# Making the next image's front among the transposed scores, with plain F32 token products, in a one-core vision layer

## The chip, the cores and the metric

The kernel runs on one NeuronCore of a Trainium2 chip. The metric is device time in microseconds (us) of one execution; before the change three executions took 276.03, 276.23 and 277.03 us.

## What is computed

One transformer layer over B = 4 images. Each image has 256 tokens (patches of 8x8x5 = 320 values), and the width is D = 256. Cut to what matters, the reference is:

```python
h = norm(patches(x) @ W_tok) * gamma                      # tokens
z = norm(h); zn = norm(z) * ln_w + ln_b
q, k, v = split(zn @ W_qkv + b_qkv)                       # 16 heads of 16
h1 = h + z + (softmax(q k^T / 4) v) @ W_proj + b_proj
x2 = norm(h1)
p = softmax(x2 @ router_w); two best of 8 experts per token
out = h1 + sum_e p_e * (gelu(x2 @ w_in[e] + b_in[e]) @ w_out[e] + b_out[e])
```

All experts are computed for all tokens, and their gates are zero where they are not chosen. The inputs are float32.

## The kernel before

Every engine has a queue written out by hand, with semaphores between them. TensorE (PE), VectorE (DVE), ScalarE (ACT), GpSimd (POOL) and SyncE (SP, which issues most transfers) each run through a loop over t = 0 to 4. In stage t the attention of image t is computed, and around it the experts of image t-1 (`layer1(t-1, e)`, `layer2(t-1, e)`, e from 0 to 7). In t = 1 and t = 2 (`front`) the front of image t+1 is made as well: `tok` (token product), `first_norm` and `second_norm` (VectorE, with `norm_factors` on GpSimd), `zn_transposes`, `znT_out` (ScalarE), `zn_split` (VectorE), `qk_product` 0 and 1 with `qk_out` and `pieces`, `v_product` with `v_out`. The fronts of images 0 and 1 are made ahead of the loop and in t = 0.

Products in float32 precision are made of split operands. An F32 operand is cut into a high part in the type F32R (one matmul record in the trace) and the rest; a product is then three F32R matmuls, hi*hi, lo*hi and hi*lo (`three`). The token product has 2 halves of tokens x 3 pieces of the patch features x 3 = 18 matmuls of 256 columns. A product of 256 features has 12.

Attention in stage t, in TensorE's order: `scores(t, h)` for 16 heads into the banks `ps_s`, whose maxima VectorE takes (`head_max`, L735). `max_piece` cuts the maxima into three bf16 pieces (L745 to L753), `max_transposes` turns them (L1077), ScalarE copies them into `m_row`, and a transfer puts them into rows of `q_st`, once for heads 0 to 7 (in the scores) and once for heads 8 to 15 (after the first pair of transposed scores). `scores_t(t, h)` (L1093) makes the transposed scores less the maxima into the two banks `ps_t`; ScalarE takes their `exp` (L484); `scores_t` of head h+2 waits for exp h. `pv` (L1109) weighs v in four groups of four heads. Then `o_out` (ScalarE), `o_transposes` (L1119), `normalise` (VectorE), `on_transposes` (L1126), `oT_high`, `oT_low`, `projection`, `attn_out` (sum, moments, `rsqrt` on GpSimd, x2 at L634), `x2_transposes` (L1144), `x2T_high`, `x2T_low` (L821), `router` (in L983, operands x2T and wa), `logits_transposes`, and on VectorE `gates`. The next image's `head_max` stand behind `gates` in VectorE's queue.

PSUM has 8 banks. `ps_x` takes, for images 2 and 3, the tokens, the zn transposes, both q,k products and v, one after another, and the transposes of the maxima of all images. ScalarE keeps one function table: Exp for the exps, Gelu for the experts, with a load between (L469). `layer1` of expert e waits for the gelu of expert e-2, which reads the same bank.

Of the kernel before, what the change touches and what calls it, by code (L numbers as in the profile page):

```python
# [37 lines left out]
P = 128  # L38
# [16 lines left out]
def build(nc, xT, w_tok, w_attn, w_in, w_out, columns, row_params, b_out, out):  # L55
    with ExitStack() as ctx:
# [26 lines left out]
        wt_hi, wt_lo = sb("wt_hi", [KF, NF, D], F32R), sb("wt_lo", [KF, NF, D], F32R)  # L83
# [20 lines left out]
        wt_raw = stage_o[0:KF, 0:NF * D].rearrange("p (f n) -> p f n", f=NF)  # L104
# [13 lines left out]
        x_raw = sb("x_raw", [KF, NF, N])  # L118
        x_hi = sb("x_hi", [KF, NF, N], F32R)
        x_lo = sb("x_lo", [KF, NF, N], F32R)  # L120
# [41 lines left out]
        d_x = sem("d_x")  # L162
# [5 lines left out]
        dve_own, s_xlo, s_wt, s_wa = sem("dve_own"), sem("s_xlo"), sem("s_wt"), sem("s_wa")  # L168
        s_half = sem("s_half")
# [51 lines left out]

        def ps_pv(b, i):

            return (ps_s if b else ps_l1)[i]
# [19 lines left out]
        def _(sp):  # L244
            def load_x(b):

                if b >= 1:
                    sp.wait_ge(s_xlo, b)
                sp.dma_start(x_raw[:], xT[:, :, b * N:(b + 1) * N]).then_inc(d_x, 16)
# [24 lines left out]
            sp.wait_ge(s_wt, 1)  # L274
            sp.dma_start(wo_raw, w_out).then_inc(d_wo, 16)
            load_x(2)
            stack(0)
            for t in range(B + 1):
# [5 lines left out]
                if t + 3 < B:  # L284
                    load_x(t + 3)
# [140 lines left out]
        def _(act):  # L426
            act.dma_start(wt_raw, w_tok).then_inc(d_wt, 16)
# [43 lines left out]
            def max_rows_out(b, hh):  # L471
                k = 2 * b + hh
                act.wait_ge(s_mT, k + 1)
                if k >= 1:
                    act.wait_ge(d_m[(k - 1) % 2], 16 * ((k - 1) // 2 + 1))
                act.activation(m_row[:], ps_x[0:3 * H // 2, 0:N], ACT.Copy).then_inc(s_mrow, 1)
# [79 lines left out]
            for t in range(B + 1):  # L556
# [22 lines left out]
                if now:  # L579
                    for h in range(H):  # L580
                        exp(t, h)
                        if h == (1 if t else 3):
                            max_rows_out(t, 1)

                if moe and now:
                    load_table(ACT.Gelu_apprx_tanh)
                if now:
                    o_out(t)
                if moe:
                    gelu(t - 1, 4)  # L590
                if front:
                    znT_out(t + 1)
# [4 lines left out]
                if front:  # L597
                    qk_out(t + 1, 0)
                if moe:
                    gelu(t - 1, 6)  # L600
                if front:
                    qk_out(t + 1, 1)
# [12 lines left out]
        def _(dve):  # L615
# [21 lines left out]

            def split_x(b):
                dve.wait_ge(d_x, 16 * (b + 1))
                if b >= 1:  # L640
                    dve.wait_ge(s_tok, b)
                link(dve.tensor_copy(x_hi[:], x_raw[:]))
                dve.tensor_tensor(x_lo[:], x_raw[:], x_hi[:].bitcast(F32), ALU.subtract).then_inc(s_xlo, 1)
# [216 lines left out]
            dve.wait_ge(d_wt, 16)  # L860
            dve.tensor_copy(wt_hi[:], wt_raw[:]).then_inc(s_half, 1)
            dve.wait_ge(d_x, 16)
            dve.tensor_copy(x_hi[:], x_raw[:]).then_inc(s_half, 1)
            dve.wait_ge(s_half, 2)
            dve.tensor_tensor(wt_lo[:], wt_raw[:], wt_hi[:].bitcast(F32), ALU.subtract).then_inc(s_wt, 1)
            dve.tensor_tensor(x_lo[:], x_raw[:], x_hi[:].bitcast(F32), ALU.subtract).then_inc(s_xlo, 1)
# [8 lines left out]
            split_x(1)  # L875
# [7 lines left out]
            for t in range(B + 1):  # L883
# [48 lines left out]
                if t + 2 < B:  # L932
                    split_x(t + 2)

                if t == 0:
                    v_out(1)
                if now:
# [3 lines left out]
                if front:  # L941
                    zn_split(t + 1)
                if now:
                    oT_low(t)
                if moe:
                    add_expert(t - 1, 4)
                if now:

                    attn_out(t, (lambda b=t + 1: pieces(b, 0)) if front else (lambda: head_max(1, 0)) if t == 0 else None)
# [4 lines left out]
                if front:  # L954
                    pieces(t + 1, 1)
# [7 lines left out]
                if front:  # L963
                    v_out(t + 1)
# [14 lines left out]
        def _(pe):  # L979
# [9 lines left out]
            def tok(b):  # L989
                if b == 0:  # L990
                    pe.wait_ge(s_half, 2)
                else:
                    pe.wait_ge(s_xlo, b + 1)
                if b >= 2:
                    pe.wait_ge(s_mrow, 2 * b)
                for tt in range(NT):
                    c = slice(tt * P, (tt + 1) * P)
                    for i, (x, w) in enumerate(((x_hi, wt_hi), (x_hi, wt_lo), (x_lo, wt_hi))):
                        if b == 0 and tt == 0 and i == 1:
                            pe.wait_ge(s_wt, 1)  # L1000
                        if b == 0 and tt == 0 and i == 2:
                            pe.wait_ge(s_xlo, 1)
                        for c3 in range(NF):
                            mm = pe.matmul(half(ps_tok(b), tt), x[:, c3, c], w[:, c3, :],  # L1004
                                           start=(i + c3 == 0), stop=(i == 2 and c3 == NF - 1))
# [59 lines left out]
            def max_transposes(b, hh):  # L1065
# [4 lines left out]
                if hh == 1:  # L1070
                    pe.wait_ge(s_mrow, 2 * b + 1)
                elif b < 2:
                    pe.wait_ge(s_qkf, 3 * b + 1)
                else:
                    pe.wait_ge(s_vaug, b + 1)
                for tt in range(NT):
                    mm = pe.matmul(ps_x[0:3 * H // 2, tt * P:(tt + 1) * P],  # L1077
# [152 lines left out]
            for t in range(B + 1):  # L1230
# [44 lines left out]
                heads(14)  # L1275

                if moe and not now:
                    layer2(t - 1, 2)
                if now:
                    for pair in range(H // 2):  # L1280
# [8 lines left out]
                        if pair == 1 and front:  # L1289
                            tok(t + 1)  # L1290
# [130 lines left out]
```

## Time and profile before

| | |
|---|---|
| median of 3 executions | 276.23 us (276.03 to 277.03) |
| profiled execution, its own time | 276.03 us |
| span of its profile | 273.9 us |
| TensorE matmuls | 218.9 us busy, 80% of the span |
| VectorE | 168.2 us, 61% |
| ScalarE | 143.1 us, 52% |
| GpSimd | 104.7 us, 38% |
| mean granted TensorE clock | 0.894 |

Busy time counts every record, and matmuls overlap in the array, so the distance from one start to the next says more about a matmul's price than its own duration. The granted clock is a share of TensorE's full speed: 1.00 is 2.4 GHz, 0.50 is 1.2 GHz. The chain is the work that ended last, followed back from the last instruction; each step of it was waited for by the next.

### The profile page before, as it was taken

Reading aid. Unit: us, or ns where it says so; the run is one execution under the profiler, and the core shown is the slowest. Engines: PE = TensorE matmul, PEld = TensorE weight load, DVE = VectorE, ACT = ScalarE, POOL = GpSimd, SP = SyncE. Lnnn points to the kernel's source line nnn. Section 1 sums busy time; section 2 is a strip of 40 time slices with the busy share of each in tenths; the row PEclk is TensorE's granted clock in tenths of the full one; section 3 lists DMA queues with packets and bytes.
Section 4 is the critical chain, followed back from the end, with each engine's and each line's share of the span. In section 5 each row is a group of like instructions: output and inputs, shape, how many; then the busy total and the mean of one; then the engine's idle time right before and its main releaser. Section 6 shows DMA issues by size and latency. Waiting matters only on the chain.

```text
span 273.9 us, 4609 instructions
## 1 busy us (share of the span) xinstructions
PE 218.9 (80%) x1696; PEld 178.2 (65%) x1696; DVE 168.2 (61%) x396; ACT 143.1 (52%) x275; POOL 104.7 (38%) x98
## 2 busy tenths in 40 slices
PE   0617447569757899999899979998999699889996
PEld 0517422155535788659786875697868457779995
DVE  1584988958645875526979755069797402646324
ACT  1203921325302638596575566875655777358352
POOL 6027399980000325263415333534154201413340
PEclk9965955558965899999999999999999999979999
DMA  7694800000450000000431000005210000001001
GB/s 203 237 424 175 228 5 0 2 2 0 112 172 0 0 4 0 7 0 2 135 97 38 3 4 0 2 1 151 81 38 5 2 2 0 0 2 38 4 0 38
DMA packets 10237, 15.18 MB, mean 55 GB/s; under 512 B 1040, under 2 KB 9496, under 8 KB 9832
## 3 DMA queue, kind: packets, MB, share of 16 engines
q1 hardware_dynamic: 9640, 13.68, 15.2%
q10 hardware_dynamic: 432, 0.83, 1.2%
q0 software_dynamic: 144, 0.39, 0.5%
q8 instruction: 13, 0.21, 0.3%
q14 instruction: 8, 0.07, 0.1%
HBM read 7.45 MB, written 1.05 MB: 31 GB/s over the span
## 4 chain that ended last, share of the span: by engine, by line
PE 57%; DVE 20%; ACT 7%; issue 7%; DMA 4%; POOL 2%; SPq 1%; ACTq 0%; DVEq 0%; POOLq 0%
PE bank L983 21%; PE bank L1214 8%; PE bank L1109 6%; DVE neg_max L735 5%; PE bank L1061 4%; PE bank L1093 4%; PE bank L1220 4%; PE bank L1004 3%; DMA x_raw<-xT_dram 2%; ACT stage_i L484 2%; DVE m_rem L749 2%; PE bank L1175 2%; DMA q_st<-piece 2%; ACT L469 1%; DVE stats L626 1%
## 5 line engine op out<-in xcount | busy, mean ns | idle before, releaser
L341 POOL TENSOR_TENSOR g_lo<-stage_o,g_hi 128x512 fp32r<-128x512 f32 x31 | 40.6, 1311 | 86.3 <-ACT g_hi L532 58.5
L484 ACT ACTIVATE stage_i<-bank 128x512 f32<-128x512 f32 x64 | 34.6, 593 | 22.9 <-PE bank L1093 22.9
L735 DVE TENSOR_REDUCE neg_max<-bank 128x2 f32<-128x512 f32 x64 | 41.6, 684 | 5.9 <-PE bank L1061 5.3
L983 PE MATMUL bank<-x2T_hi,wi_hi 128*128 128x256 f32 x128 | 38.3, 300 | 0.0
L983 PE MATMUL bank<-x2T_lo,wi_hi 128*128 128x256 f32 x128 | 36.7, 287 | 0.0
L983 PE MATMUL bank<-x2T_hi,wi_lo 128*128 128x256 f32 x128 | 36.6, 286 | 0.0
L1061 PE MATMUL bank<-k_st,q_st 96*128 96x256 bf16 x128 | 26.0, 322 | 11.4 <-DVE neg_max L735 6.1
L526 ACT ACTIVATE stage_o<-bank,cols 128x256 f32<-128x256 f32 x64 | 26.8, 473 | 9.2 <-PE bank L983 9.0
L765 DVE SCALAR_TENSOR_TENSOR stage_o<-bank,gate,stage_o 128x256 f32<-128x256 f32 x46 | 20.1, 477 | 14.2 <-PE bank L1220 14.2
L1214 PE MATMUL bank<-wo_hi,g_hi 128*128 128x256 f32 x128 | 27.6, 297 | 0.4 <-DVE stage_o L765 0.4
L1093 PE MATMUL bank<-q_st,k_st 99*128 99x256 bf16 x128 | 22.9, 294 | 5.2 <-ACT stage_i L484 3.8
L1220 PE MATMUL bank<-wo_hi,g_lo 128*128 128x256 f32 x128 | 25.9, 284 | 0.0
L1214 PE MATMUL bank<-wo_lo,g_hi 128*128 128x256 f32 x128 | 25.7, 283 | 0.0
L983 PEld LDWEIGHTS bank<-x2T_hi,wi_hi 128*128 128x128 f32 x128 | 24.7, 193 | 0.5
L983 PEld LDWEIGHTS bank<-x2T_lo,wi_hi 128*128 128x128 f32 x128 | 24.7, 193 | 0.0
L983 PEld LDWEIGHTS bank<-x2T_hi,wi_lo 128*128 128x128 f32 x128 | 24.7, 193 | 0.0
L1061 PEld LDWEIGHTS bank<-k_st,q_st 96*128 96x128 bf16 x128 | 10.3, 108 | 22.1 <-DVE neg_max L735 13.0
L532 ACT ACTIVATE g_hi<-stage_o 128x512 fp32r<-128x512 f32 x32 | 20.3, 634 | 4.1 <-PE bank L1220 3.2
L1214 PEld LDWEIGHTS bank<-wo_hi,g_hi 128*128 128x128 f32 x128 | 19.7, 191 | 2.7 <-issue 2.4
L1093 PEld LDWEIGHTS bank<-q_st,k_st 99*128 99x128 bf16 x128 | 9.5, 102 | 17.1 <-ACT stage_i L484 11.8
L1220 PEld LDWEIGHTS bank<-wo_hi,g_lo 128*128 128x128 f32 x128 | 19.9, 191 | 0.0
L1214 PEld LDWEIGHTS bank<-wo_lo,g_hi 128*128 128x128 f32 x128 | 19.9, 191 | 0.0
(137 smaller groups left out, 451.3 us busy)
## 6 DMA issues: line engine op xcount, KB each, us to landing
q_st<-piece SPq DMA_DIRECT2D x24, 128.0 KB, 2.3
k_st<-piece SPq DMA_DIRECT2D x21, 128.0 KB, 2.3
stage_i<-w_in_dram SPq DMA_DIRECT2D x1, 2048.0 KB, 8.9
stage_o<-w_out_dram SPq DMA_DIRECT2D x1, 2048.0 KB, 13.6
x_raw<-xT_dram SPq DMA_DIRECT2D x4, 336.0 KB, 3.6
stage_a<-w_attn_dram SPq DMA_DIRECT2D x1, 1032.0 KB, 8.6
out_dram<-stage_o SPq DMA_DIRECT2D x3, 256.0 KB, 2.2
rowp<-row_params_dram ACTq DMA_DIRECT2D x1, 384.0 KB, 6.2
```

Source lines behind the costliest of these rows:

```text
L341: pool.tensor_tensor(g_lo[e % 2][:], g[e % 2][:], g_hi[e % 2][:].bitcast(F32), ALU.subtract).then_inc(s_glo, 1)
L484: act.activation(probs[:, h % (2 * G), :, :], both(ps_t[h % 2]), ACT.Exp, scale=SCALE).then_inc(s_exp, 1)
L526: last = act.activation(g[e % 2][:, hc, :], half(ps_hidden(b, e), hc), ACT.Gelu_apprx_tanh, bias=bin_[:, e, hc:hc + 1])
L532: act.activation(g_hi[e % 2][:], g[e % 2][:], ACT.Copy).then_inc(s_ghi, 1)
L735: dve.tensor_reduce(neg_max[:, :, h], both(ps_s[h % 2]), AX, ALU.max, negate=True).then_inc(s_max, 1)
L765: ins = dve.scalar_tensor_tensor(out=a[:, tt, :], in0=half(ps_expert(b, e), tt), scalar=gate[b % 2][:, tt, e:e + 1], in1=a[:, tt, :], op0= ...
L983: mm = pe.matmul(o, w, x, start=(i == 0), stop=(i == len(pairs) - 1))
L1061: mm = pe.matmul(half(ps_s[h % 2], tt), q_st[0:MROW, h, tt * P:(tt + 1) * P], k_st[0:MROW, h, :], start=True, stop=True)
L1093: mm = pe.matmul(half(ps_t[h % 2], tt), k_st[0:KSC, h, tt * P:(tt + 1) * P], q_st[0:KSC, h, :], start=True, stop=True)
L1109: mm = pe.matmul(ps_pv(b, gr // 2)[32 * j:32 * j + 32, (gr % 2) * N:(gr % 2 + 1) * N], v_aug[:, tt, h, :], probs[:, h % (2 * G), tt, :], s ...
L1214: pe.matmul(o, g_hi[e % 2][:, hc, t_], w[:, e, hc, :], start=(i == 0), stop=False)
L1220: mm = pe.matmul(o, g_lo[e % 2][:, hc, t_], wo_hi[:, e, hc, :], start=False, stop=(hc == NC - 1))
```

## The change

Three things change together.

- Tokens are plain F32 products: `wt` and `xs` are used as loaded, 6 matmuls per image for 18. The splits of x and of W_tok on VectorE are gone (`split_x` and four operations at the start). The patches of all four images have a place of their own in `xs` and are loaded at the start, with no waits.
- The front of image t+1 stands earlier in t = 1 and t = 2. On TensorE, `tok` is ahead of the transposed scores, `zn_transposes` after their fifth pair, `qk_product` 0 behind the eighth, `qk_product` 1 behind the last `pv`, `v_product` ahead of the projection. On ScalarE, `znT_out` stands after exp 10, `qk_out` 0 after exp 15, `qk_out` 1 after `o_out`. On VectorE, `zn_split` and `pieces` 0 stand ahead of `normalise`, `pieces` 1 ahead of `oT_low`, `v_out` behind it.
- The transposes of the maxima of images 1 (second half), 2 and 3 go into `ps_t[1]` and `ps_s[1]` instead of `ps_x`.

```diff
+        def ps_max(b, hh):
+
+            return ps_x if 2 * b + hh <= 2 else (ps_t, ps_s)[hh][1]
...
             sp.dma_start(stage_i[:], w_in).then_inc(d_wi, 16)
-            sp.wait_ge(s_wt, 1)
             sp.dma_start(wo_raw, w_out).then_inc(d_wo, 16)
             load_x(2)
+            load_x(3)
...
                         exp(t, h)
                         if h == (1 if t else 3):
                             max_rows_out(t, 1)
+                        if front and h == 10:
+                            znT_out(t + 1)
+                        if front and h == 15:
+                            qk_out(t + 1, 0)
...
                 if t == 0:
                     v_out(1)
+                if front:
+                    zn_split(t + 1)
+                    pieces(t + 1, 0)
                 if now:
                     normalise(t)
                 if moe:
                     add_expert(t - 1, 3)
                 if front:
-                    zn_split(t + 1)
+                    pieces(t + 1, 1)
                 if now:
                     oT_low(t)
+                if front:
+                    v_out(t + 1)
...
+                for tt in range(NT):
+                    at_ = b * N + tt * P
+                    for c3 in range(NF):
+                        mm = pe.matmul(half(ps_tok(b), tt), xs[:, c3, at_:at_ + P], wt[:, c3, :],
+                                       start=(c3 == 0), stop=(c3 == NF - 1))
                 mm.then_inc(s_tok, 1)
...
                 heads(14)
+                if front:
+                    tok(t + 1)
...
                             max_transposes(t, 1)
                         if pair == 0 and moe:
                             layer1(t - 1, 4)
-                        if pair == 1 and front:
-                            tok(t + 1)
                         if pair in (2, 4) and t == 0:
                             qk_product(1, (2, 4).index(pair))
                         if pair == 4 and moe:
                             layer1(t - 1, 5)
+                        if pair == 4 and front:
+                            zn_transposes(t + 1)
+                        if pair == 7 and front:
+                            qk_product(t + 1, 0)
                         if pair in (3, 5, 7):
                             pv(t, pair // 2 - 1)
                     pv(t, G - 1)
                     if t == 0:
                         v_product(1)
+                if front:
+                    qk_product(t + 1, 1)
...
                     o_transposes(t)
+                if moe:
+                    layer1(t - 1, 6)
+                if now:
+                    on_transposes(t)
                 if front:
-                    zn_transposes(t + 1)
-                if moe:
-                    layer1(t - 1, 6)
-                if now:
-                    on_transposes(t)
+                    v_product(t + 1)
                 if moe:
                     layer2(t - 1, 4)
-                if front:
-                    qk_product(t + 1, 0)
                 if now:
                     projection(t)
```

TensorE's queue in t = 2, at the second pair of transposed scores (L1093 writes them) and the tokens of image 3 (L1004), before the change:

```order
L1093 MATMUL bank<-q_st,k_st 128x256
L1004 MATMUL bank<-wt_hi,x_hi 128x256 [waits s_mrow,s_xlo]
L1004 MATMUL bank<-wt_hi,x_hi 128x256 x2
L1004 MATMUL bank<-wt_lo,x_hi 128x256 x3
L1004 MATMUL bank<-wt_hi,x_lo 128x256 x3
L1004 MATMUL bank<-wt_hi,x_hi 128x256 x3
L1004 MATMUL bank<-wt_lo,x_hi 128x256 x3
L1004 MATMUL bank<-wt_hi,x_lo 128x256 x3
L1093 MATMUL bank<-q_st,k_st 128x256 [waits s_exp]
```

The changed kernel at the end of the plain scores (L1038 writes them), with the tokens (L981) and the first transposed pair (L1070):

```order
L1038 MATMUL bank<-k_st,q_st 128x256 [waits s_max]
L1038 MATMUL bank<-k_st,q_st 128x256
L981 MATMUL bank<-wt,xs 128x256 [waits s_vaug,d_x3]
L981 MATMUL bank<-wt,xs 128x256 x5
L1070 MATMUL bank<-q_st,k_st 128x256 [waits s_exp,s_accini,d_m0]
```

The tokens went from behind the second transposed pair to ahead of the first, and 18 matmuls became 6; their wait for the split of x became one for the load.

ScalarE's queue in t = 2, from the exps of heads 2 to 15 on (L484), before the change; L493 is `o_out`, L526 and L532 are the gelu of expert 4 and its high part, L440 is `znT_out`:

```order
L484 ACTIVATE stage_i<-bank 128x512 [waits s_pv,s_ST] x14
L469 ACT_TABLE_LOAD
L469 ACTIVATE warm<-nhalf 128x1 [waits s_warm]
L493 ACTIVATE stage_o<-bank 128x512 [waits s_onTp,s_pv]
L493 ACTIVATE stage_o<-bank 128x512
L526 ACTIVATE stage_o<-bank,cols 128x256 [waits s_glo,s_l1]
L526 ACTIVATE stage_o<-bank,cols 128x256
L532 ACTIVATE g_hi<-stage_o 128x512 [waits s_l2,s_gelu]
L440 ACTIVATE znT<-bank,cols 128x256 [waits s_znhi,s_znlo,s_znTp]
L441 ACTIVATE znT<-bank,cols 128x256
```

The same place in the changed kernel, where L481 is the exp, L437 `znT_out`, L449 and L453 `qk_out`, L490 `o_out`:

```order
L481 ACTIVATE stage_i<-bank 128x512 [waits s_pv,s_ST] x9
L437 ACTIVATE znT<-bank,cols 128x256 [waits s_znhi,s_znlo,s_znTp]
L438 ACTIVATE znT<-bank,cols 128x256
L481 ACTIVATE stage_i<-bank 128x512 [waits s_pv,s_ST] x5
L449 ACTIVATE piece<-bank,cols 128x256 [waits s_rem0,d_stack,s_qkp]
L449 ACTIVATE piece<-bank,cols 128x256
L453 ACTIVATE stage_a<-bank,cols 128x256 x2
L466 ACT_TABLE_LOAD
L466 ACTIVATE warm<-nhalf 128x1 [waits s_warm]
L490 ACTIVATE stage_o<-bank 128x512 [waits s_onTp,s_pv]
L490 ACTIVATE stage_o<-bank 128x512
L449 ACTIVATE piece<-bank,cols 128x256 [waits s_rem1,d_stack,s_qkp]
```

`znT_out` now stands between exp 10 and exp 11, the first `qk_out` between the exps and the table load, and the second between `o_out` and the gelu of expert 4.

## Rows read from the trace of the kernel before

**Rows 1.** Timeline of TensorE, t=2: start us, us, engine line op, [idle before <-releaser]

```profile
157.01 0.61 PE L1093 MATMUL bank<-q_st,k_st 99*128 99x256 bf16 x4 [0.21 <-DMA q_st<-m_row]
...
160.63 0.28 PE L1077 MATMUL bank<-ident_b,m_piece 128*24 128x128 bf16 x2 [1.60 <-DVE m_piece L753]
...
189.72 0.55 PE L1144 MATMUL bank<-cols,x 128*128 128x128 f32 x3 [1.18 <-DVE x L634]
```

**Rows 2.** Chain that ended last, t=2: start us, us, what

```profile
162.99 2.12 PE bank L1004 x18
...
173.24 1.86 PE bank L1109 x32
...
176.72 0.87 PE bank L1119 x8
...
190.37 1.43 PE bank L983 x12
```

**Rows 3.** Timeline of ScalarE, t=2

```profile
159.80 1.06 ACT L484 ACTIVATE stage_i<-bank 128x512 f32<-128x512 f32 x2
...
162.80 1.08 ACT L484 ACTIVATE stage_i<-bank 128x512 f32<-128x512 f32 x2 [1.48 <-PE bank L1093]
...
168.28 1.09 ACT L484 ACTIVATE stage_i<-bank 128x512 f32<-128x512 f32 x2 [0.73 <-PE bank L1093]
...
170.16 1.08 ACT L484 ACTIVATE stage_i<-bank 128x512 f32<-128x512 f32 x2 [0.80 <-PE bank L1093]
...
171.71 2.17 ACT L484 ACTIVATE stage_i<-bank 128x512 f32<-128x512 f32 x4 [0.46 <-PE bank L1093]
...
173.89 1.28 ACT L469 ACT_TABLE_LOAD   x1
...
176.25 0.84 ACT L526 ACTIVATE stage_o<-bank,cols 128x256 f32<-128x256 f32 x2
...
178.06 0.57 ACT L440 ACTIVATE znT<-bank,cols 128x256 f32<-128x256 f32 x1 [0.31 <-PE bank L1014]
...
182.85 0.84 ACT L452 ACTIVATE piece<-bank,cols 128x256 bf16<-128x256 f32 x2 [0.92 <-PE bank L983]
```

**Rows 4.** Timeline of TensorE and ScalarE, starts in t=1, routers of t=1, t=2

```profile
103.94 0.61 PE L1093 MATMUL bank<-q_st,k_st 99*128 99x256 bf16 x4
...
107.06 1.06 ACT L484 ACTIVATE stage_i<-bank 128x512 f32<-128x512 f32 x2
...
138.81 0.28 PE L983 MATMUL bank<-x2T_hi,wa_hi 128*128 128x256 f32 x1
...
193.06 0.28 PE L983 MATMUL bank<-x2T_hi,wa_hi 128*128 128x256 f32 x1
```

**Rows 5.** The plain F32 product of b_out: its group by shape, its timeline in t=2

```profile
L1175 PE MATMUL bank<-bo,stage_o 8*128 8x256 f32 x16 | 4.5, 400 | 0.1
...
147.32 1.13 PE L1175 MATMUL bank<-bo,stage_o 8*128 8x256 f32 x4
```

**Rows 6.** Chain that ended last, start of the program

```profile
7.32 0.57 DVE x_hi L863
...
7.93 4.81 PE bank L1004 x18
```

**Rows 7.** Timeline of TensorE and VectorE, t=3, projection's end to x2's transposes

```profile
235.31 0.40 PE L1214 MATMUL bank<-wo_hi,g_hi 128*128 128x256 f32 x2
...
238.29 1.67 DVE L634 TENSOR_SCALAR x<-stage_o,mv_h,rstd 128x256 f32<-128x256 f32 x2 [0.82 <-POOL rstd L332]
...
240.02 0.66 PE L1144 MATMUL bank<-cols,x 128*128 128x128 f32 x4 [1.71 <-DVE x L634]
...
241.34 0.69 DVE L821 TENSOR_TENSOR x2T_lo<-bank,x2T_hi 128x512 fp32r<-128x512 f32 x1 [0.59 <-ACT x2T_hi L506]
```

**Rows 8.** Stretches, t=3: us, busy us of PE, PEld, DVE, ACT, POOL, PEclk, DMA

```profile
238.00:240.00 2.00, 0.31 (x3) 0.10 (x1) 1.71 (x3) 0.00 (x0) 1.49 (x2) 1.00 0.00 0
...
242.00:243.00 1.00, 1.00 (x7) 1.00 (x6) 0.03 (x1) 0.67 (x2) 0.16 (x1) 0.50 0.06 16
```

More of the change, by code:

```diff
@@ L82, in build @@
         warm = sb("warm", [P, 1])
-        wt_hi, wt_lo = sb("wt_hi", [KF, NF, D], F32R), sb("wt_lo", [KF, NF, D], F32R)
+        wt = sb("wt", [KF, NF, D])
         stage_a = sb("stage_a", [P, NC * (4 * P + 2 * D + E)])
@@ L115, in build @@
         o_n = oT[:, 0:NT, :]
-        x_raw = sb("x_raw", [KF, NF, N])
-        x_hi = sb("x_hi", [KF, NF, N], F32R)
-        x_lo = sb("x_lo", [KF, NF, N], F32R)
+        xs = sb("xs", [KF, NF, B * N])
         stats = sb("stats", [P, NT, 6])
@@ L159, in build @@
         g_hi, g_lo = ([sb(f"g_{n}{i}", [P, NC, N], F32R) for i in range(2)] for n in ("hi", "lo"))
-        d_x = sem("d_x")
+        d_x = [sem(f"d_x{b}") for b in range(B)]
         d_wt, d_wa, d_wi, d_wo, d_out = sem("d_wt"), sem("d_wa"), sem("d_wi"), sem("d_wo"), sem("d_out")
@@ L426, in _ @@
         def _(act):
[L427 removed]
+            act.dma_start(wt[:], w_tok).then_inc(d_wt, 16)
             act.dma_start(rowp[:], row_params.partition_broadcast(P)).then_inc(d_rowp, 16)
@@ L636, in normed @@
                 return ins
[L638 to L643, printed above, removed]
             def wa_low(cols_, chunk):
@@ L858, in first_acc @@
                 dve.tensor_tensor(acc[b % 2][:], both(ps_t[0]), acc[b % 2][:], ALU.add).then_inc(s_accini, 1)
[L860 to L866, printed above, removed]
             link(dve.memset(wa_hi[:, :, OR + E:OR + P].bitcast(F32), 0.0))
@@ L947, in _ @@
                 if now:
-                    attn_out(t, (lambda b=t + 1: pieces(b, 0)) if front else (lambda: head_max(1, 0)) if t == 0 else None)
+                    attn_out(t, (lambda: head_max(1, 0)) if t == 0 else None)
                 if t == 0:
@@ L953, in _ @@
                     add_expert(t - 1, 5)
-                if front:
-                    pieces(t + 1, 1)
                 if now:
@@ L990, in tok @@
                 if b == 0:
-                    pe.wait_ge(s_half, 2)
-                else:
-                    pe.wait_ge(s_xlo, b + 1)
+                    pe.wait_ge(d_wt, 16)
+                pe.wait_ge(d_x[b], 16)
                 if b >= 2:
-                    pe.wait_ge(s_mrow, 2 * b)
+                    pe.wait_ge(s_vaug, b)
+                if b == 2:
+                    pe.wait_ge(s_mrow, 3)
                 for tt in range(NT):
[L997 to L1005, printed above, removed]
+                    at_ = b * N + tt * P
+                    for c3 in range(NF):
+                        mm = pe.matmul(half(ps_tok(b), tt), xs[:, c3, at_:at_ + P], wt[:, c3, :],
+                                       start=(c3 == 0), stop=(c3 == NF - 1))
                 mm.then_inc(s_tok, 1)
@@ L1069, in max_transposes @@
                     pe.wait_ge(s_identb, 1)
[L1070 to L1075, printed above, removed]
+                if b + hh == 0:
+                    pe.wait_ge(s_qkf, 1)
+                elif b == 0:
+                    pe.wait_ge(s_mrow, 1)
+                elif 2 * b + hh == 2:
+                    pe.wait_ge(s_qkf, 4)
                 for tt in range(NT):
-                    mm = pe.matmul(ps_x[0:3 * H // 2, tt * P:(tt + 1) * P],
+                    mm = pe.matmul(ps_max(b, hh)[0:3 * H // 2, tt * P:(tt + 1) * P],
                                    m_piece[hh][:, tt, :, :].rearrange("p r h -> p (r h)"), ident_b[:],
@@ L1299, in _ @@
                         v_product(1)
+                if front:
+                    qk_product(t + 1, 1)
                 if moe and not now:
```

31 lines of the change are left out of this document (6 added, 25 removed).

## The prediction

> **What bounds the kernel now.** I read the page's busy shares first (the table above: TensorE far ahead of the others). A share is a mean over stages, so then, for t=2, the timeline of TensorE and what ended its waits: 1.60 us ahead of the second transposes of maxima, on VectorE's pieces of them, and 1.18 us on x2 ahead of x2's transposes [rows 1]. Between them the chain has products back to back [rows 2], and ScalarE's timeline shows how the sixteen exps run: 0.54 us each, with pauses where TensorE puts other work between two pairs [rows 3]. So a middle stage (t=1 or t=2, about 54.25 us apart by their router products at 138.81 and 193.06 [rows 4]) is bound by TensorE's order, and by ScalarE while the exps run. The last part of a stage hangs on one string: projection, norm, x2's transposes, router, gates, and only then the next image's maxima on VectorE. I price the change on that string: how much later does the router of each stage start?
>
> **Token products.** Before, 18 products of 256 columns with one record each: 2.12 us at full clock [rows 2]. After, 6 plain F32 products. The trace has plain F32 only in b_out's product: two programmed products stand as four records, 400 ns each on the mean and 1.13 us from the first start to the last end [rows 5]. So a programmed product is two records, and six are twelve. Lower bound: 12 records at twice the F32R pitch (2.12/18 = 0.118): 12 x 0.22 = 2.6 us. The upper one is b_out's own 1.06 us for two (its 1.13 less the overlap of the last record with what follows), times three: 3.2 us. I take 2.8, nearer the lower, because in a row of six the end is paid once. So each token product costs TensorE +0.7 us, not less (bounds +0.5 and +1.1). The Trainium skill, "FP8 and Floating Point Precision", section on TensorE's precision, says that true FP32 takes four passes through the array; by that it would be 24 passes for 18, 2.83 us, an estimate from the page, and the sum would stay as it is by the rows' 2.8.
>
> **Start.** VectorE's split of the patches goes: x_hi is made from 7.32 on, TensorE starts at 7.93 and runs 4.81 us [rows 6], 0.27 a product, over twice the later pitch. After, TensorE starts at about 7.4; 12 records at twice 0.22 us, less the fixed part, 0.43, are 5.1, with an end of 0.2: done at 12.7, as before (7.93 + 4.81 = 12.74). Sum 0; bounds -0.4 (no end) and +1.0 (b_out's rate doubled: 6.4 us). The later splits (two operations on VectorE for each image) and the token product of image 1 lie beside longer work: costed at 0, cover being VectorE's pieces of image 0 and its waits for TensorE. The loads issued at once stand behind x(0) and the attention weights in SyncE's queue, and w_in and w_out are first touched by ScalarE long after both have landed: 0.
>
> **Middle stage t=2, step by step.** *Scores to exps.* Scores end at 156.8 (the first transposed pair starts at 157.01 after 0.21 of waiting [rows 1]). Tokens move here: 156.8 + 2.8 = 159.6. First pair, exp 0 at 160.0 (before 159.80 [rows 3], it was ScalarE's table load that held it). Layer 2 of expert 2, 1.5; the maxima's transposes, 0.2 (their pieces are ready now, so the 1.60 us wait is filled: this is the change's gain); layer 1 of expert 4, 1.5; second pair at 163.25, exp 2 at 163.7 against 162.80. Behind it no tokens stand any more, so exps 2 to 7 run through to 166.95; 0.7 for the first pv before exp 8; then layer 1 of expert 5, 1.88 as from 168.28 to 170.16, and the new zn transposes, 0.42: exp 10 at 169.95. Here ScalarE takes znT (0.57 and as much again less their overlap [rows 3], 1.03) and goes on with exps 11 to 15: last exp ends at 174.2, against 171.71 + 2.17 = 173.88. Net +0.3: the wait that was filled is paid back by znT and the longer tokens.
>
> *After the exps.* Transposed scores of head 15 wait for exp 13, so TensorE is through with them at 173.5. Then the first q,k product, 1.43 (12 matmuls as in [rows 2]): 174.95. pv groups 2 and 3, 1.86: 176.8. Second q,k product 178.25 (it waits for ScalarE's reading of the shared bank, until 176.65, no loss). Layer 2 of expert 3: 179.75; oT's transposes 0.87: 180.65. ScalarE meanwhile: q,k out 1.57 (0.84, and the same for the f32 copy, less overlap [rows 3]) from 175.1, table 1.4: 178.05, o_out 1.05: 179.1, the second q,k out: 180.7, gelu of expert 4, 0.84: 181.5. Layer 1 of expert 6 needs that gelu's bank, so TensorE stands for 0.9 us, where before gelu 4 began at 176.25, right after o_out, and nothing waited. Then 183.0; on-transposes 183.4; the v product, now ahead of the projection, 184.85; layer 2 of expert 4, 186.35; projection 187.8. VectorE has oT_low by 185.3, so it does not hold the projection.
>
> *Projection to router.* With two expert products behind the projection, t=3 of before has exactly this order: projection ends at 235.31, x2's transposes start 4.7 us later, at 240.02, after 1.71 us of waiting, x2 itself taking 1.67 us for two [rows 7]. x2_lo ends at 241.34 + 0.69, 2.0 us after the transposes' start. So transposes at 192.5 and router at 194.5. Before: 193.06 [rows 4]. **t=2 costs +1.45 us.** The v and second q,k products no longer fill TensorE's wait for the norm, that is what is late next.
>
> **Middle stage t=1.** The same, but here VectorE's pieces were ready in time and nothing is filled. Tokens start at 103.94 where the first pair was [rows 4]: 106.75; exp 0 at 107.2 (107.06 before); exp 2 at 110.8. The pattern of t=2, moved back by 54.25, has exp 2 at 109.45, so t=1 is 1.35 later than it throughout: **+2.8 us**.
>
> **After that.** Stack transfers of q and k can start about 7 us earlier, but no reader gains: the next image's first maxima run on VectorE behind the gates, which hang on the router. Costed at 0, cover: router to gates. VectorE's queue: pieces of image t+1 now stand ahead of oT_low and normalise, done at 178.4 and 184.55, each before its successor's input or need. Maxima's transposes in other banks: 0. Sum 0 + 2.8 + 1.45 = 4.25. Against the profiled execution's own 276.03 (span 273.9 and 2.1 around it; the median of the three is 276.23, 0.2 more) this gives 280.3; I say 280.4.
>
> **Rivals.**
> *A. The clock falls.* After the same wait in t=3, 238 to 240 us with 0.31 busy, the granted clock is 0.50 in 242 to 243 [rows 8], so 1.2 GHz instead of 2.4. It meets some 12 of the 18 matmuls up to the router's end, 0.11 more each: 1.3 us. After the waits of 1.60 and 1.18 us [rows 1] it did not fall. The new stages have 0.9 and 1.8 us of waiting within ten. One fall gives 281.6, two 282.9. The Trainium skill ("TensorE: Matmul & The Clock Gate", Part 1) says the same in kind: activity lifts the throttle and idling brings it back.
> *B. The holes do not come.* If ScalarE reaches gelu 4 in time (q,k out and the table load overlapping better) and x2 takes 0.75 instead of 1.67 because GpSimd's g_lo lies elsewhere, 0.9 + 0.9 come off each stage: 280.3 - 3.6 = 276.7, no change.
> *C. Faster.* It decides if what is moved into the exps hides there wholly: tokens behind gelu 3 and the table load (which end at 107.06 in t=1, 3.1 us after tokens could start) and znT in ScalarE's pauses, 0.46 to 1.48 us [rows 3], so that the last exp is no later, and behind it TensorE runs without a hole. Then each stage saves its old wait of 1.18 us and 0.35 of zn transposes: 276.0 - 3.1 = 272.9. For it: those pauses exist. Against: the pauses are TensorE's own work, which is not removed, and between exps 0 and 2 stand two expert products, 3 us, over 1.1 us of exps.
> *D. Plain F32 at b_out's rate, cold at the start:* +0.4 in each middle stage and +1.0 at the start: 282.1.
>
> **How the numbers follow.** Forecast (279 to 281.3) 0.45; A 0.28; D 0.07; B 0.10; C 0.10. Own range of the forecast: 279 to 281.3. The range leaves out C and what lies above A's double fall: 276.5 to 282.9. No change can be told within 0.5%, 1.4 us (274.9 to 277.6): faster is C, 0.10; same is B, 0.10; slower is the rest, 0.80.
>
> **What the profile after would show.** Token products 2.6 to 3.2 us in the middle stages. Wait of TensorE for maxima's pieces in t=2 gone, and none in t=1 to lose. znT between exps. Router of t=1 at about 141.6, of t=2 at about 197.3 (193.06 + 4.25). Waits of 0.9 us ahead of layer 1 of expert 6 (for gelu 4) and 1.8 ahead of x2's transposes. Wrong if the projection starts less than 12 us behind the last exp, if x2's transposes wait for less than 1.2 us, or if t=0 moves by more than 1 us.

## The result: 280.3 us, 1.4% slower

Four executions of the changed kernel took 279.20, 279.46, 281.19 and 281.21 us (median 280.32), the kernel before beside them 276.21: a ratio of 1.0141 (95% interval 1.0089 to 1.0193). The forecast was 280.4. The profiled execution took 279.46 us, with a span of 277.3 and a mean granted clock of 0.902. All ratios in this document are of fast executions alone; one that took over 1.5% more than the fastest of its kernel counts as slow.

The tokens, as the chain of work that ended last shows them in t=1 (start us, us, what), between the last product of the scores' part and the first transposed pair:

```profile
101.55 1.44 PE bank L964 x12
102.98 2.59 PE bank L981 x12
105.57 0.44 PE bank L1070 x4
```

Twelve records for 6 programmed products, 2.59 us, where 18 records took 2.12 [rows 2]: +0.47 us for an image. TensorE's timeline of the changed kernel, in the order of t=1, t=2 and t=3: the waits, and the first product of each router.

```profile
127.10 0.39 PE L964 MATMUL bank<-x2T_hi,wi_hi 128*128 128x256 f32 x1 [0.56 <-ACT stage_o L523]
138.07 0.33 PE L1121 MATMUL bank<-cols,x 128*128 128x128 f32 x1 [1.72 <-DVE x L631]
140.44 0.28 PE L964 MATMUL bank<-x2T_hi,wa_hi 128*128 128x256 f32 x1
...
182.56 0.39 PE L964 MATMUL bank<-x2T_hi,wi_hi 128*128 128x256 f32 x1 [0.56 <-ACT stage_o L523]
193.53 0.33 PE L1121 MATMUL bank<-cols,x 128*128 128x128 f32 x1 [1.72 <-DVE x L631]
195.90 0.28 PE L964 MATMUL bank<-x2T_hi,wa_hi 128*128 128x256 f32 x1
...
247.22 0.28 PE L964 MATMUL bank<-x2T_hi,wa_hi 128*128 128x256 f32 x1
```

Both new waits are there: the first for gelu 4 (L523), the second for x2 (L631), where 1.18 us stood in t=2 [rows 1]. The wait of 1.60 us for the maxima's pieces [rows 1] is gone. The routers tell where the time went (first product of each, us; those of before in t=1 and t=2 are [rows 4]):

| | t=0 | t=1 | t=2 | t=3 | end of span |
|---|---|---|---|---|---|
| before | 85.86 | 138.81 | 193.06 | 243.10 | 273.9 |
| after | 84.86 | 140.44 | 195.90 | 247.22 | 277.3 |
| difference gained in this stretch | -1.00 | +2.63 | +1.21 | +1.28 | -0.72 |

The waits of TensorE that the timeline lists between one router and the next add up to 3.83 us before and 5.59 after in t=1 (+1.76), and to 4.79 and 4.76 in t=2 (-0.03). With +0.47 for the tokens that is 2.2 of the 2.63 and 0.4 of the 1.21. The rest lies in distances too short to be listed as waits, part of it at the transposed scores: four of their records take 0.61 us where they run freely and 0.88 where they wait for an exp, and in t=2 the timeline has two such rows of 0.88 before and three after. In t=2 the wait that was filled (1.60) paid for the two that came. In t=1 there was none to fill.

ScalarE's timeline after, t=2, exps (L481) and znT (L437, L438):

```profile
165.00 3.25 ACT L481 ACTIVATE stage_i<-bank 128x512 f32<-128x512 f32 x6 [1.48 <-PE bank L1070]
168.98 1.08 ACT L481 ACTIVATE stage_i<-bank 128x512 f32<-128x512 f32 x2 [0.73 <-PE bank L1070]
171.29 0.60 ACT L481 ACTIVATE stage_i<-bank 128x512 f32<-128x512 f32 x1 [1.22 <-PE bank L1070]
171.78 0.56 ACT L437 ACTIVATE znT<-bank,cols 128x256 f32<-128x256 f32 x1
172.23 0.57 ACT L438 ACTIVATE znT<-bank,cols 128x256 f32<-128x256 f32 x1
172.68 2.77 ACT L481 ACTIVATE stage_i<-bank 128x512 f32<-128x512 f32 x5
```

znT stands between exp 10 and exp 11, and TensorE's own work keeps ScalarE waiting ahead of exps 2, 8 and 10, as before [rows 3]. The pause ahead of exp 12 (0.46) is gone. The last exp ends 35.0 us behind the router ahead of it (175.45 - 140.44), where it was 35.1 before (173.88 - 138.81): the forecast +0.3 did not show. So all of t=2's loss lies behind the exps: from the last exp to the router it is 20.45 us after (195.90 - 175.45) and 19.18 before (193.06 - 173.88).

In t=3 no instruction was moved (the transposes of the maxima alone write other banks), and it grew by 1.28 us. The stretches there (us, busy us of PE, PEld, DVE, ACT, POOL, then the granted clock, DMA):

```profile
202.00:204.00 2.00, 1.70 (x12) 0.77 (x11) 2.00 (x5) 2.00 (x5) 1.30 (x2) 1.00 0.00 0
204.00:206.00 2.00, 1.91 (x11) 1.27 (x12) 1.97 (x5) 0.66 (x2) 2.00 (x2) 1.00 0.00 0
206.00:208.00 2.00, 2.00 (x12) 2.00 (x12) 1.64 (x4) 0.00 (x0) 0.42 (x1) 0.54 0.39 131
208.00:210.00 2.00, 2.00 (x13) 1.72 (x12) 1.02 (x2) 0.84 (x2) 0.56 (x1) 0.61 0.00 0
```

The shares of 0.54 and 0.61 make about 3.4 us at 0.50, so 1.2 GHz, while TensorE was busy, after stretches with 1.70 and 1.91 us of work in 2.00. Before the change the fall lay at 242 us and after [rows 8]; the changed kernel has none there, though its wait ahead of x2's transposes (1.71 us) is as long.

### The profile page after: what moved, and what is told of

It reads as the page before. It is cut to its first block, busy times and chain, and to the rows that moved or that the text cites. A ratio compares the mean times of both kernels' runs of the same rounds, so it can differ in the third digit from the quotient of the medians.

```text
span 277.3 us, 4544 instructions
## 1 busy us (share of the span) xinstructions
PE 221.5 (80%) x1672; PEld 177.9 (64%) x1672; DVE 162.3 (59%) x386; ACT 142.9 (52%) x275; POOL 101.3 (37%) x98
## 4 chain that ended last, share of the span: by engine, by line
PE 51%; DVE 20%; issue 13%; ACT 10%; POOL 4%; DMA 2%; ACTq 0%; POOLq 0%; DVEq 0%
PE bank L964 20%; PE bank L1191 8%; DVE neg_max L725 5%; PE bank L1038 4%; PE bank L1086 4%; PE bank L981 4%; PE bank L1197 4%; PE bank L1070 3%; ACT stage_i L481 3%; DMA xs<-xT_dram 2%; PE bank L1152 2%; DVE m_rem L739 2%; POOL g_lo L338 1%; DVE stats L623 1%; ACT stage_a L453 1%
## 5 line engine op out<-in xcount | busy, mean ns | idle before, releaser
L338 POOL TENSOR_TENSOR g_lo<-stage_o,g_hi 128x512 fp32r<-128x512 f32 x31 | 39.5, 1275 | 96.8 <-ACT g_hi L529 69.1
L481 ACT ACTIVATE stage_i<-bank 128x512 f32<-128x512 f32 x64 | 34.9, 595 | 21.0 <-PE bank L1070 21.0
L1038 PE MATMUL bank<-k_st,q_st 96*128 96x256 bf16 x128 | 26.1, 321 | 11.3 <-DVE neg_max L725 6.5
L523 ACT ACTIVATE stage_o<-bank,cols 128x256 f32<-128x256 f32 x64 | 26.8, 473 | 9.1 <-PE bank L964 8.9
L1070 PE MATMUL bank<-q_st,k_st 99*128 99x256 bf16 x128 | 23.4, 293 | 6.1 <-ACT stage_i L481 4.7
L1191 PE MATMUL bank<-wo_hi,g_hi 128*128 128x256 f32 x128 | 27.4, 296 | 0.9 <-DVE stage_o L755 0.9
L1038 PEld LDWEIGHTS bank<-k_st,q_st 96*128 96x128 bf16 x128 | 10.3, 108 | 22.0 <-DVE neg_max L725 13.5
L1070 PEld LDWEIGHTS bank<-q_st,k_st 99*128 99x128 bf16 x128 | 9.6, 102 | 19.0 <-ACT stage_i L481 13.5
```

The lines of the kernel that those rows point to most:

```text
L338: pool.tensor_tensor(g_lo[e % 2][:], g[e % 2][:], g_hi[e % 2][:].bitcast(F32), ALU.subtract).then_inc(s_glo, 1)
L481: act.activation(probs[:, h % (2 * G), :, :], both(ps_t[h % 2]), ACT.Exp, scale=SCALE).then_inc(s_exp, 1)
L523: last = act.activation(g[e % 2][:, hc, :], half(ps_hidden(b, e), hc), ACT.Gelu_apprx_tanh, bias=bin_[:, e, hc:hc + 1])
L1038: mm = pe.matmul(half(ps_s[h % 2], tt), q_st[0:MROW, h, tt * P:(tt + 1) * P], k_st[0:MROW, h, :], start=True, stop=True)
L1070: mm = pe.matmul(half(ps_t[h % 2], tt), k_st[0:KSC, h, tt * P:(tt + 1) * P], q_st[0:KSC, h, :], start=True, stop=True)
L1191: pe.matmul(o, g_hi[e % 2][:, hc, t_], w[:, e, hc, :], start=(i == 0), stop=False)
```

## Experiments

Executions of one kernel differ by up to 6 us (in the first group of runs the kernel before took 273.22 to 279.61). So each experiment is judged by the distances between routers in its profile, and by its ratio to the kernel before on the same chip. The kernel before had medians of 276.36 beside the first four and 277.06 beside the last four. The changed kernel was not run again beside them: where a ratio is set against its 1.0141, the two come from different groups of runs.

| | ratio to before (95%) | t=1 | t=2 | t=3 |
|---|---|---|---|---|
| before | 1 | 52.95 | 54.25 | 50.04 |
| after | 1.0141 (1.0089 to 1.0193) | 55.58 | 55.46 | 51.32 |
| tok_only | 1.0045 (0.9995 to 1.0096) | 53.43 | 56.79 | 49.67 |
| order_only | 1.0203 (1.0155 to 1.0252) | 54.75 | 54.96 | 50.10 |
| gelu_first | 1.0016 (0.9976 to 1.0056) | 54.69 | 54.63 | 49.32 |
| v_hole | 1.0143 (1.0099 to 1.0188) | 55.28 | 55.25 | 50.28 |
| glo_first | 0.9929 (0.9903 to 0.9955) | 54.61 | 54.54 | 48.38 |
| fill_both | 1.0188 (1.0134 to 1.0241) | 53.85 | 55.46 | 53.05 |
| tok_back | 1.0372 (1.0343 to 1.0402) | 59.27 | 59.06 | 50.41 |
| hybrid_glo | 0.9917 (0.9883 to 0.9951) | 53.69 | 53.33 | 48.37 |

### The two halves of the change: tok_only and order_only

tok_only is the kernel before with plain F32 tokens and all loads at the start, its order untouched. order_only is the changed kernel with the split F32R tokens and the loads of before.

```diff
  tok_only, in the kernel before:
-                    for i, (x, w) in enumerate(((x_hi, wt_hi), (x_hi, wt_lo), (x_lo, wt_hi))):
+                        mm = pe.matmul(half(ps_tok(b), tt), xs[:, c3, at_:at_ + P], wt[:, c3, :],
  order_only, in the changed kernel: the same two lines the other way round
```

Expected of the first:

> The kernel before, with the token part alone: plain F32 products, patches loaded at once, no splits; the order of the queues is that of before. My theory (the order of the middle stages is what costs, tokens cost 2.59 instead of 2.12 us in each, and the start gains 1.1): router to router 52.95 + 0.5 = 53.4 us from t=0 to t=1, 54.25 + 0.5 = 54.7 from t=1 to t=2, and the whole 276.2 - 1.1 + 0.9 = 276.0 us. Rival (the tokens and their loads cost the 4 us, through clock falls or transfers that collide): about 280.

and of the second:

> The changed kernel with the token part undone: split F32R tokens and the loads of before, in the new order of the queues and with the new banks. My theory: router to router 55.1 (t=0 to 1) and 55.0 (t=1 to 2), start as before, so 276.2 + 2.15 + 0.75 = 279.1 us. Rival (tokens cost it): about 276.

In t=1 the tokens alone cost 0.48 us (53.43 - 52.95) and the order alone 1.80: together 2.28 of the 2.63. Some 0.3 us of what is missing is the clock's: the low clock that runs on behind t=0's router ended sooner in order_only (granted 0.93 in 90 to 92 us, 0.67 in the kernel before), and its first token product comes 17.64 us behind that router, against 17.96 in the changed kernel. In t=2 the order alone costs 0.71. The distance of tok_only's t=2 holds a fall of the clock, at 148 to 152 us, in the same part of the stage (the next image's scores) as in t=3 of the changed kernel:

```profile
146.00:148.00 2.00, 1.80 (x10) 0.89 (x8) 2.00 (x5) 1.25 (x3) 2.00 (x3) 1.00 0.00 0
148.00:150.00 2.00, 2.00 (x13) 1.89 (x13) 1.97 (x4) 0.00 (x0) 1.02 (x1) 0.66 0.39 131
150.00:152.00 2.00, 2.00 (x11) 1.72 (x11) 0.56 (x3) 0.76 (x2) 0.00 (x0) 0.50 0.00 0
```

Behind the fall the tokens' share can be read: from the first transposed pair to the router it is 36.49 us in tok_only (195.29 - 158.80) and 36.05 in the kernel before (193.06 - 157.01), +0.44.

So the order is the larger part of the loss in the stage distances. The ratios agree in kind, but can't be added: order_only alone has 1.0203, more than the whole change (their intervals overlap), and tok_only's interval reaches below 1. By the whole time both expectations were too low: tok_only had a median of 277.99 us against 276.0 expected (the execution that was profiled took 279.62), order_only 280.61 against 279.1. The distances met them within 0.4 us, but for the fall.

### The hole ahead of layer 1 of expert 6: gelu_first

```diff
-                if front:
-                    qk_out(t + 1, 1)
                 if moe:
                     gelu(t - 1, 4)
+                if front:
+                    qk_out(t + 1, 1)
```

> The changed kernel with one swap on ScalarE: gelu of expert 4 ahead of the second copy-out of q,k. My theory (TensorE's wait of 0.56 us and more for that gelu lies on the path to the projection): the wait goes, the projection comes 0.7 us earlier in t=1 and t=2, and the whole is 280.3 - 1.4 = 278.9 us. Rival (the wait only moves, to the v product that needs the copy-out or to x2's transposes): no change, 280.3.

Confirmed: 0.89 us less in t=1 and 0.83 in t=2, and no wait is listed any more ahead of layer 1 of expert 6. The ratio fell from 1.0141 to 1.0016, 3.5 us, of which these two are 1.7. No fall of the clock shows in the profile ahead of the router of t=3, and that stage took 49.32 us against 51.32: 2.0 us that are the clock's. They lie wholly between the router of t=2 and the first transposed pair, which is the stretch with the fall: 20.17 us in the changed kernel (216.07 - 195.90) and 18.18 here (212.99 - 194.81). The pair in each, the changed kernel first:

```profile
216.07 0.61 PE L1070 MATMUL bank<-q_st,k_st 99*128 99x256 bf16 x4 [0.21 <-DMA q_st<-m_row]
```

```profile
212.99 0.61 PE L1070 MATMUL bank<-q_st,k_st 99*128 99x256 bf16 x4 [0.20 <-DMA q_st<-m_row]
```

### The wait ahead of x2's transposes: v_hole, fill_both, glo_first

v_hole puts the v product back behind the projection, to fill the wait, and its copy on VectorE with it.

```diff
-                if front:
-                    v_product(t + 1)
                 if moe:
                     layer2(t - 1, 4)
...
                     layer1(t - 1, 7)
+                if front:
+                    v_product(t + 1)
```

> The changed kernel with the v product behind layer 1 of expert 7, so in TensorE's wait of 1.72 us for x2, instead of ahead of the projection, and v's copy-out on VectorE moved with it. My theory (work ahead of the projection is on the path, work in that wait is free): projection 1.5 us earlier in t=1 and t=2, wait for x2 down to 0.3, the whole 280.3 - 3.0 = 277.3 us. Rival (VectorE or GpSimd hold x2 whatever TensorE does, and the wait stays): under 0.5 us gained.

It missed: 0.3 and 0.2 us. The wait ahead of x2's transposes did go down to 0.33 us, but the projection now waits. The first row is TensorE's, at the projection of t=1, the next four VectorE's ahead of it:

```profile
130.78 0.36 PE L964 MATMUL bank<-wa_hi,oT_hi 128*128 128x256 f32 x1 [0.95 <-DVE oT_lo L789]
```

```profile
127.58 1.26 DVE L690 TENSOR_TENSOR stage_a<-stage_a,piece 128x512 f32<-128x512 f32 x1
128.88 0.43 DVE L695 CAST piece<-stage_a 128x512 bf16<-128x512 f32 x1
129.34 0.69 DVE L697 TENSOR_TENSOR piece<-stage_a,piece 128x512 bf16<-128x512 f32 x1
129.95 0.68 DVE L789 TENSOR_TENSOR oT_lo<-bank,oT_hi 128x512 fp32r<-128x512 f32 x1
```

With the v product gone, the projection waits for oT_low, which stands behind pieces 1 of the next image. In the changed kernel the v product (1.43 us) covered that. So fill_both takes gelu_first and v_hole and moves the pieces too:

```diff
-                if front:
-                    pieces(t + 1, 1)
                 if now:
                     oT_low(t)
...
                 if now:
                     x2T_low(t)
+                if front:
+                    pieces(t + 1, 1)
```

> The changed kernel with both of TensorE's waits filled: gelu 4 ahead of the second q,k copies; v product behind layer 1 of expert 7 (its copy on VectorE later too); and pieces 1 of the next image behind x2T_low on VectorE, so that oT_low no longer stands behind them. My theory: in the run that moved the v product alone the projection came only 0.3 us earlier because oT_low stood behind pieces 1. With all three it starts 27.1 us behind the tokens of its stage (29.1 in the changed kernel, 28.8 in the run of the v product alone), x2's transposes wait for less than 0.3 us, and the routers are about 53.6 and 53.5 us apart in t=1 and t=2 (55.5 in the changed kernel); t=3 unchanged: about 276.5 us. Rival: something else holds the projection (GpSimd's part of gelu 4, or ScalarE's high part of oT), and no more comes than the 0.9 of the gelu and the 0.3 of the v product: 54.4 each, 278.

Up to the router it went as the theory has it: the projection of t=1 starts 27.4 us behind the stage's tokens (27.1 expected), x2's transposes wait 0.33 us, and the distance is 53.85. Then the gain is paid back, and the whole is 280.94 us where 276.5 was expected. The stage t=2 is 55.46, no shorter than in the changed kernel, and its time from the router of t=1 to the tokens is 19.55 us against 17.84. TensorE's timeline, then VectorE's behind the router of t=2:

```profile
140.86 0.48 PE L1191 MATMUL bank<-wo_hi,g_hi 128*128 128x256 f32 x2 [1.69 <-DVE stage_o L755]
```

```profile
192.57 0.68 DVE L690 TENSOR_TENSOR stage_a<-stage_a,piece 128x512 f32<-128x512 f32 x1
193.29 0.43 DVE L695 CAST piece<-stage_a 128x512 bf16<-128x512 f32 x1
193.75 1.64 DVE L697 TENSOR_TENSOR piece<-stage_a,piece 128x512 bf16<-128x512 f32 x1
195.31 0.86 DVE L755 SCALAR_TENSOR_TENSOR stage_o<-bank,gate,stage_o 128x256 f32<-128x256 f32 x2
196.10 0.74 DVE L718 TENSOR_TENSOR v_aug<-bank,rowp 128x256 f32<-128x256 f32 x2
196.76 0.16 DVE L817 TENSOR_REDUCE lg_max<-bank 128x2 f32<-128x16 f32 x1
```

The pieces and v's copy now hold the router's maximum (L817), and with it the gates and the next image's maxima. One of the pieces' operations (L697) takes 1.64 us there and 0.69 in v_hole's t=1. A stretch of low clock at 204 to 208 us adds to its t=3. Both variants filled TensorE's wait with work whose other half is VectorE's. glo_first shortens the wait instead. x2 takes 1.67 us where GpSimd's part of gelu 6 starts right behind the rsqrt, in t=1 of the changed kernel (VectorE, then GpSimd):

```profile
136.34 1.67 DVE L631 TENSOR_SCALAR x<-stage_o,mv_h,rstd 128x256 f32<-128x256 f32 x2 [0.83 <-POOL rstd L329]
```

```profile
135.59 0.72 POOL L329 TENSOR_TENSOR rstd<-var_h,nhalf 128x2 f32<-128x2 f32 x1 [2.91 <-DVE var_h L801]
136.28 1.26 POOL L338 TENSOR_TENSOR g_lo<-stage_o,g_hi 128x512 fp32r<-128x512 f32 x1
```

GpSimd had 2.91 us with nothing to do ahead of it, and gelu 6 was ready by 132.81. The edit is one exchange:

```diff
-                if now:
-                    rsqrt(t)
-                if moe:
+                if moe and now:
                     g_low(t - 1, 6)
+                if now:
+                    rsqrt(t)
+                if moe and not now:
+                    g_low(t - 1, 6)
```

> The changed kernel with one thing moved: GpSimd makes the rest of gelu 6 ahead of the rsqrt instead of behind it, so that it no longer runs beside VectorE's x2. My theory: x2 takes 1.67 us for two only because GpSimd works beside it; alone it takes about 0.75, TensorE's wait ahead of x2's transposes goes from 1.72 to 0.8 us, and each router of t=1 to 3 comes 0.9 us nearer to the one before: 54.7, 54.6, about 50.4; 280.3 - 2.7 = 277.6 us. Rival: x2 has its length by itself, or the operation moved delays the rsqrt by as much: distances of 55.5 as before it, 280.3 us.

GpSimd, VectorE and TensorE in its t=1, a fence for each:

```profile
131.42 1.29 POOL L338 TENSOR_TENSOR g_lo<-stage_o,g_hi 128x512 fp32r<-128x512 f32 x1 [0.25 <-ACT g_hi L531]
134.08 0.71 POOL L329 TENSOR_TENSOR rstd<-var_h,nhalf 128x2 f32<-128x2 f32 x1 [1.37 <-DVE var_h L803]
```

```profile
134.83 0.73 DVE L633 TENSOR_SCALAR x<-stage_o,mv_h,rstd 128x256 f32<-128x256 f32 x2 [0.83 <-POOL rstd L329]
```

```profile
135.62 0.33 PE L1123 MATMUL bank<-cols,x 128*128 128x128 f32 x1 [0.78 <-DVE x L633]
```

x2 takes 0.73 us, the rsqrt comes no later behind var_h, and the wait is 0.78: 0.97 and 0.92 us less in t=1 and t=2, as expected. The time fell further than the 277.6 I expected, to 274.65 us, a ratio of 0.9929: faster than the kernel before. In the profile t=3 is 48.38, shorter than the changed kernel's by 2.94: 0.9 is x2's, 2.0 the fall of the clock that did not happen, as in gelu_first. Another 1.5 us lie ahead of the router of t=0, where nothing was edited, and are the clock's: from 76 to 82 us it was granted 0.98 here and 0.54 in the changed kernel. fill_both has 1.00 there, and its router of t=0 came nearly as soon (83.70 against 83.38). The Trainium skill, "SBUF — State Buffer", section "Who interferes with whom", says that VectorE in a two-port mode and GpSimd share a port pair and that the one which comes second is held up for the whole instruction; these rows agree in kind: the operation is 1.67 us with GpSimd's 1.26 us beside it and 0.73 without.

### Tokens back behind the second pair: tok_back

```diff
                 heads(14)
-                if front:
-                    tok(t + 1)
...
+                        if pair == 1 and front:
+                            tok(t + 1)
```

> The changed kernel with the token products back behind the second pair of transposed scores in t=1 and t=2. My theory: in t=1 TensorE is busy either way, so the router distance stays at 55.6; in t=2 the wait for the pieces of the maxima, 1.6 us before the change, comes back, and the distance is 57.0 in place of 55.5: about 282 us. Rival: tokens ahead of the transposed scores are what delays the exps, and back behind the second pair they hide beside ScalarE: 54.5 in t=1 and at most 55.5 in t=2: 279.

The whole took 287.46 us, and both theories fell for the distances: 59.27 and 59.06, 3.7 and 3.6 us more. What I had left out is the zn transposes, which stayed behind the fifth pair. TensorE in t=1, then in t=2:

```profile
117.87 0.66 PE L991 MATMUL bank<-cols,zn 128*128 128x128 f32 x4 [1.01 <-DVE zn L631]
```

```profile
168.29 0.28 PE L1054 MATMUL bank<-ident_b,m_piece 128*24 128x128 bf16 x2 [1.60 <-DVE m_piece L743]
...
179.00 0.66 PE L991 MATMUL bank<-cols,zn 128*128 128x128 f32 x4 [1.00 <-DVE zn L631]
```

zn is not there, TensorE stands for 1.0 us in each stage, and exps 10 to 15 and the first q,k product behind it shift. In t=2 the wait of 1.60 us for the maxima's pieces came back, as I had priced it, and the listed waits of that stage add up to 7.56 us (4.76 in the changed kernel). In t=1 they add up to 6.02 (5.59), so waits are the smaller part there. The last exp ends 1.2 us later than in the changed kernel (36.32 us behind the router of t=0, 35.12 there), and the rest lies where the clock was low, behind the exps and ahead of the router (the last row):

```profile
120.00:122.00 2.00, 1.16 (x7) 0.32 (x7) 1.64 (x2) 2.00 (x5) 1.71 (x3) 1.00 0.00 0
122.00:124.00 2.00, 1.82 (x12) 1.57 (x13) 0.34 (x1) 0.95 (x2) 0.00 (x0) 0.81 0.00 0
124.00:126.00 2.00, 2.00 (x16) 1.10 (x19) 0.00 (x0) 1.16 (x4) 0.00 (x0) 0.50 0.00 0
...
144.00:146.00 2.00, 2.00 (x11) 2.00 (x11) 0.57 (x1) 1.21 (x3) 0.63 (x1) 0.50 0.00 0
```

So the tokens' early place is what the early zn transposes need, at a price of about 1 us in each stage. What the falls of the clock add is not the order's alone, since they lie elsewhere from profile to profile.

### A version from the two: hybrid_glo

The order of before, with plain F32 tokens and loads at the start, image 3's tokens ahead of the transposed scores in t=2, and GpSimd's exchange. Of its edits against the kernel before, those on TensorE (the last line is the new choice of the bank for the maxima's transposes):

```diff
                 heads(14)
+                if t == 2:
+                    tok(t + 1)
...
-                        if pair == 1 and front:
+                        if pair == 1 and t == 1:
                             tok(t + 1)
...
+            return ps_s[1] if (b, hh) == (2, 1) else ps_x
```

> The kernel before with: plain F32 tokens and all loads at once; the tokens of image 3 alone ahead of the transposed scores, with one bank of its own for the maxima's transposes of image 2; GpSimd's part of gelu 6 ahead of the rsqrt. All else stands as before the change. My theory: the start gives 0.9 us, tokens cost 0.5 in t=1 and t=2, the filled wait in t=2 gives 1.6, and the shorter x2 gives 0.9 in t=1 to t=3 (in t=1 and t=2 less if VectorE's pieces hold it there): distances of 52.6, 52.4, 49.1, about 272 us, faster than both kernels. Rival: the wait filled in t=2 comes back at the exps, and x2 is held by pieces in t=1 and t=2: 53.4, 54.0, 49.2: 275 us.

274.56 us, a ratio of 0.9917, faster than both kernels and level with glo_first, but not the 272 I expected; the rival's 275 is nearer. In t=1 the exchange gave nothing (53.69, tok_only 53.43). VectorE's pieces stand between var_h and x2 there, and var_h itself now runs beside GpSimd's part of gelu 6. VectorE, then GpSimd:

```profile
133.25 1.20 DVE L803 TENSOR_SCALAR var_h<-mv_h 128x2 f32<-128x2 f32 x1
136.14 0.73 DVE L633 TENSOR_SCALAR x<-stage_o,mv_h,rstd 128x256 f32<-128x256 f32 x2
```

```profile
133.13 1.29 POOL L338 TENSOR_TENSOR g_lo<-stage_o,g_hi 128x512 fp32r<-128x512 f32 x1 [2.60 <-ACT stage_o L525]
```

var_h takes 1.20 us where it takes 0.17 in tok_only: the 0.96 us saved on x2 were paid ahead of it. By these two kernels the exchange helps where GpSimd is through with gelu 6 before VectorE reaches var_h (132.7 and 133.83 us in glo_first's t=1), and not where it is not. In t=2 the filled wait does pay: 53.33, where the order of before gave 54.25 with cheaper tokens. t=3 is 48.37, as in glo_first. gelu_first and glo_first together were not run; by their distances they would add up, which stays an inference.

## Why the forecast came out, step by step

- **Tokens.** Forecast 2.8 us, measured 2.59: the lower bound, twice the F32R pitch, was the price, and the term was 0.2 too large in each stage. b_out's end, which I had partly added, is overlapped. The estimate from the four passes that the Trainium skill, "FP8 and Floating Point Precision", section "TensorE Precision Notes", gives true FP32 was 2.83, and these rows are 0.24 below it.
- **Start.** Forecast 0. The first tokens took 5.10 us up to the moments, from 7.01 us on, as worked out, but the patches landed 0.3 us sooner, and the router of t=0 came 1.0 us sooner. In ten profiles that router lies between 83.38 and 86.63 us, in the two with the old start at 85.86 and 85.77. Part of that spread is the clock's, as told under glo_first. No effect of the change can be read from it; the sum's 0 is neither shown nor refuted.
- **t=2.** Forecast +1.45, measured +1.21. The parts err in both directions: up to the last exp +0.3 was forecast and -0.06 measured, from there to the router +1.15 and +1.27. The filled wait, znT between the exps, the hole and the longer wait for x2 are all there (hole 0.56 as listed, forecast 0.9; x2 1.72, forecast 1.8). gelu_first and glo_first show that both lie on the string.
- **t=1.** Forecast +2.8, measured +2.63 (2.28 by the two halves run apart, of 2.6 with the clock's 0.3).
- **After that: missed.** "Costed at 0" is what failed: t=3 gave +1.28 us, and the last stretch -0.72. The clock did it. Rival A had a fall as its mechanism, but ahead of the routers and behind the waits of 0.9 and 1.8 us. No fall came there in the changed kernel's profile; it came at 206 to 210 us, where the waits listed in the 9 us ahead are 0.46 us and less. In others it did come where A has it: ahead of tok_back's router of t=1 (0.50 in 144 to 146 us) and, at t=3, in order_only (0.50 in 244 to 246) and v_hole. So A is not refuted as a mechanism; a single profile does not tell where a fall lies. With no fall ahead of the router t=3 takes 49.32 us (gelu_first); the changed kernel lost 2.0 to it and the kernel before 0.7 to its own at 242.
- **Signs of being wrong.** Two of the three came out at their edge. The projection starts 11.9 us behind the last exp in t=1 and t=2, where less than 12 was to mean wrong, and t=0 moved by 1.00 us, where more than 1 was. The first is met by 0.1 us. The forecast's own steps had the projection start at about 186.35, 12.15 behind an exp that ends at 174.2, so that bound left no room; it does not tell against the mechanism, which has it 8.8 behind the last exp before the change. x2's transposes wait 1.72 us, well above 1.2.
- **Rival B** named the right lever: x2 at 0.75 us if GpSimd's work lay elsewhere. One exchange does that (0.73), and the kernel is then faster than before.

The total, +4.25, met a span longer by 3.4 and a median longer by 4.1. Part of that agreement is chance, since a start that came sooner and a fall of the clock lie within it. What the order and the tokens cost by the distances of t=1 and t=2 is 3.84. The profiled execution is also one of the two faster ones of four; the other two took 281.2. What sets apart the executions of one kernel stays open: the mean granted clock of the kernel before ran from 0.883 to 0.931 in them, but only one profile of each kernel was taken.

## What to carry over

Price a reordering on the string that ends each stage, and for each product moved ask which wait it used to cover: here two products had covered the norm, and taking them away cost more than the filled wait returned. A wait is better shortened than filled: work that fills TensorE's idle time has a second half on VectorE, which then holds the next step. Look first at what the other engines do beside the operation that is waited for; one exchange in GpSimd's queue gave 0.9 us in each of three stages, about two thirds of what the change had cost, and it gives nothing where it only moves GpSimd beside another operation of the same chain.

## What was not expected of the hardware

- The same VectorE operation (x2, two of 128x256 in F32) takes 0.73 us with GpSimd idle and 1.67 with GpSimd's 1.26 us subtraction beside it. A tiny one (var_h, 128x2) goes from 0.17 to 1.20.
- The granted clock falls to 0.50 for about 3.4 us in the scores' part of a stage in some profiles (the changed kernel's t=3, tok_only's t=2, fill_both's t=3) and not in others of nearly the same order. In the changed kernel it cost 2.0 us, half of what the whole change cost.
